# Holding 15 chunks instead of ten across a change of batch, and turning 16 chunks a batch by blocks

### What does this kernel compute?

```python
def _L0_conv_ref(X, pattern, Wq, bq, Wk, bk):
    pat_k = pattern @ Wk.T + bk
    qry = jnp.einsum('bnld,ed->bnle', X, Wq) + bq
    weight = jnp.einsum('kd,bnld->bnlk', pat_k, qry) / temperature   # sqrt(128)
    weight = jax.nn.softmax(weight, axis=3)
    return jnp.einsum('bnlk,kd->bnld', weight, pattern)

def _gn(v, G=32, eps=1e-5):
    g = v.reshape(B_, H_, W_, G, C_ // G)
    m = jnp.mean(g, axis=(1, 2, 4), keepdims=True)
    s = jnp.var(g, axis=(1, 2, 4), keepdims=True)
    return ((g - m) / jnp.sqrt(s + eps)).reshape(v.shape)

x = x + _L0_conv_ref(_gn(x), pattern, Wq, bq, Wk, bk)
```

### Which lines change?

The chunks held over a change of batch go from 10 to 15 (`HELD_FROM` from 8 to 7), so 35 chunks of a batch are loaded twice instead of 40. Before the first step ten chunks are still transposed ahead (`AHEAD_CHUNKS`). The loads into freed slabs stand in a table (`AHEAD_AT`) that puts 35 loads beside chunks 11 to 40, in place of one load beside each chunk from 7 to 46. Blocks are read up to 12 chunks ahead in place of 9, but not until 3 chunks before the reader that frees their buffer ends; the last batch keeps 9. Sixteen chunks of a batch are turned by blocks in place of 14 (in batch 0, where blocks begin at chunk 16, ten in place of eight); the last batch keeps its own pattern. The statistics follow one schedule in all batches, and it starts its second pair at step 44 in place of 30 (33 in the first batch).

```diff
--- before.py
+++ after.py
@@ -16,7 +16,7 @@
 SLABS = 10
 SLAB_BUFS = 5
 PAIRS = SLABS // 2
-HELD_FROM = 8
+HELD_FROM = 7
 CHUNKS = SLABS * SLAB_CHUNKS
 HELD = (SLABS - HELD_FROM) * SLAB_CHUNKS
 AGAIN = CHUNKS - HELD
@@ -33,17 +33,18 @@
 BLOCK = 32
 BLOCKS = P // BLOCK
 RAWS, LAST_RAWS = 3, 6
-READ_LEAD = 9
-
-TURNED = (2, 6, 8, 10, 12, 14, 16, 20, 25, 29, 33, 38, 42, 46)
+
+READ_LEAD, FREE_LEAD, LAST_READ_LEAD = 12, 3, 9
+
+TURNED = (3, 7, 9, 11, 13, 15, 17, 19, 21, 25, 29, 33, 37, 41, 45, 48)
 
 LAST_TURNED = (0, 2, 4)
 LAST_GROUPS = len(LAST_TURNED) * GROUP_CHUNK
 BLOCKS_FROM = 16
 
 
-TURNED_AHEAD = HELD * GROUP_CHUNK
-STATS_FROM_FIRST = (0, 33, 58, 83, 109, 134)
+AHEAD_CHUNKS = 10
+TURNED_AHEAD = AHEAD_CHUNKS * GROUP_CHUNK
 RING_READ_LEAD = 3
 HIGHEST = 3.0e38
 
@@ -54,8 +55,10 @@
 STORE_LAG = 7
 STORES = HELD + XBUFS
 
-STATS_FROM = (0, 30, 60, 85, 110, 134)
-AHEAD_FROM, AHEAD_FROM_FIRST = 7, 7
+STATS_FROM = (0, 44, 67, 89, 112, 134)
+
+AHEAD_AT = (11, 12, 13, 14, 14, 15, 15, 16, 17, 17, 18, 19, 20, 20, 21, 22, 23, 23, 24, 25,
+            26, 27, 28, 29, 30, 31, 32, 33, 34, 35, 36, 37, 38, 39, 40)
 SUM_AT, MEAN_AT, SQUARES_AT, MOMENTS_AT, SCALE_AT = 137, 139, 142, 144, 147
 POOL_VARIANCES_AT, POOL_SQUARES_AT, POOL_RSTD_AT = 133, 136, 141
 NORM_PE, NORM_DVE, NORM_POOL = 3, 9, 4
@@ -67,7 +70,8 @@
     assert C == P and K == P
     tokens = H * W_
     assert tokens == P * CHUNKS * CHUNK_T
-    assert SLABS == 2 * SLAB_BUFS and XBUFS + RAWS >= HELD
+    assert len(AHEAD_AT) == HELD_FROM * SLAB_CHUNKS
+    assert SLABS == 2 * SLAB_BUFS and XBUFS + RAWS >= AHEAD_CHUNKS
     CW = C // NG
     W1 = C + 1
     inv_sqrt_d = float(C) ** -0.5
@@ -209,7 +213,7 @@
         def raw_reader(n):
 
             if n < RAWS:
-                return XBUFS + n if XBUFS + n < HELD else -1
+                return XBUFS + n if XBUFS + n < AHEAD_CHUNKS else -1
             if n < first_last:
                 return by_blocks[n - RAWS]
             return by_blocks[n - LAST_RAWS] if n >= first_last + LAST_RAWS else -1
@@ -220,6 +224,15 @@
                 return w * GROUP_CHUNK + 2 * i - 7
             e = (block_number[w] - first_last) * GROUP_CHUNK + i
             return (B - 1) * STEPS + 1 + e * 5 * GROUP_CHUNK // LAST_GROUPS
+
+        def read_beside(n):
+
+            if n >= first_last:
+                return by_blocks[n] - LAST_READ_LEAD
+            return max(by_blocks[n] - READ_LEAD, by_blocks[n - RAWS] - FREE_LEAD if n >= RAWS else 0)
+
+        reads = [read_beside(n) for n in range(len(by_blocks))]
+        assert reads == sorted(reads)
 
 
         turns = {turn_step(w, i): (w, i) for w in by_blocks for i in range(GROUP_CHUNK)}
@@ -288,16 +301,14 @@
 
             def load_ahead(b, a):
 
-                at = a - (AHEAD_FROM if b else AHEAD_FROM_FIRST)
-                if at < 0 or at >= HELD_FROM * SLAB_CHUNKS:
-                    return
-                j, i = SLAB_BUFS + at // SLAB_CHUNKS, at % SLAB_CHUNKS
-                to = b + 1 + j // SLABS
-                if to >= B:
-                    return
-                if i == 0:
-                    wait_pair(b + 1, (j - SLAB_BUFS) // 2)
-                load_piece(to, j % SLABS, i)
+                for at in range(HELD_FROM * SLAB_CHUNKS):
+                    j, i = SLAB_BUFS + at // SLAB_CHUNKS, at % SLAB_CHUNKS
+                    to = b + 1 + j // SLABS
+                    if AHEAD_AT[at] != a or to >= B:
+                        continue
+                    if i == 0:
+                        wait_pair(b + 1, (j - SLAB_BUFS) // 2)
+                    load_piece(to, j % SLABS, i)
 
             def load_first(i):
 
@@ -325,8 +336,9 @@
                 wait_stored(w)
                 refill(w)
                 load_ahead(b, a)
-                if w + READ_LEAD in block_number:
-                    read_blocks(w + READ_LEAD)
+                for n, beside in enumerate(reads):
+                    if beside == w:
+                        read_blocks(by_blocks[n])
 
         @block.gpsimd
         def _(pool):
@@ -542,7 +554,7 @@
             def stats_due(b, k):
 
 
-                begin = STATS_FROM if b else STATS_FROM_FIRST
+                begin = STATS_FROM
                 if b + 1 >= B or k >= begin[PAIRS]:
                     return []
                 p = max(i for i in range(PAIRS) if begin[i] <= k)
```

### What does the profiler show before the change?

One profiled execution on the slowest core, in us unless ns is written; L12 is line 12 of the kernel. 1 busy time (PEld: TensorE's weight loads), 2 busy tenths in 40 slices (PEclk: granted clock), 3 DMA queues, 4 the chain that ended last, 5 costly groups with the idle time before them and its releaser, 6 DMA issues.

```text
span 2381.1 us, 71836 instructions
## 1 busy us (share of the span) xinstructions
PE 2301.0 (97%) x20608; PEld 2290.6 (96%) x20608; DVE 2158.5 (91%) x11324; ACT 2174.8 (91%) x6835; POOL 1227.1 (52%) x1240
## 2 busy tenths in 40 slices
PE   0699999999999999999999999999999999999999
PEld 0599999999999999999999999999999999999999
DVE  6899998999989998999989999899998999988887
ACT  0499999999999999999999999999999999999998
POOL 0155555555555555555555555555555555555555
PEclk9999999999999999999999999999999999999999
DMA  9899999999999999999999999999999999798997
GB/s 385 313 308 326 324 343 299 289 321 352 336 289 304 336 327 333 283 332 302 352 332 269 324 331 332 313 286 346 324 328 302 304 327 340 235 243 214 275 286 214
DMA packets 727841, 736.87 MB, mean 309 GB/s; under 512 B 583584, under 2 KB 584096, under 8 KB 727456
## 3 DMA queue, kind: packets, MB, share of 16 engines
q1 hardware_dynamic: 668992, 496.12, 70.9%
q10 hardware_dynamic: 58464, 236.15, 25.6%
HBM read 496.24 MB, written 235.93 MB: 307 GB/s over the span
## 4 chain that ended last, share of the span: by engine, by line
PE 95%; DVE 2%; DMA 2%; SPq 0%; issue 0%; POOL 0%; ACT 0%; DVEq 0%; ACTq 0%
PE mix_ps L689 34%; PE logit_ps L673 34%; PE turn_ps L682 16%; PE xT_ps L653 11%; DVE stats L464 2%; DMA slab<-in_x_dram 2%; SPq L253 0%; PE logit_ps L632 0%; DVE shift_sb L515 0%; PE logit_ps L639 0%; PE logit_ps L626 0%; ACT y_sb L397 0%; POOL spread L351 0%; POOL dev L349 0%; DVE shift_sb L524 0%
## 5 line engine op out<-in xcount | busy, mean ns | idle before, releaser
L375 POOL TENSOR_TENSOR x_sb<-x_sb,y_sb 128x384 f32<-128x384 f32 x959 | 962.3, 1004 | 836.2 <-ACT y_sb L397 835.9
L397 ACT ACTIVATE y_sb<-mix_ps,rsum 128x128 f32<-128x128 f32 x3597 | 1057.0, 369 | 69.1 <-DVE rsum L531 42.8
L515 DVE CUSTOM_DVE_ANT_0 shift_sb<-logit_ps,bias_sb 128x128 f32<-128x128 f32 x3600 | 895.7, 299 | 172.9 <-PE logit_ps L673 164.2
L689 PE MATMUL mix_ps<-pat_aug,prob_sb 128*128 128x129 f32 x7200 | 1002.2, 275 | 0.9 <-ACT prob_sb L410 0.8
L689 PEld LDWEIGHTS mix_ps<-pat_aug,prob_sb 128*128 128x128 f32 x7200 | 898.2, 192 | 2.1 <-ACT y_sb L397 1.2
L673 PE MATMUL logit_ps<-M_sb,xT_sb 128*128 128x128 f32 x4842 | 672.9, 275 | 0.0
L464 DVE BATCH_NORM_STATS2 stats<-slab 128x6 f32<-128x360 f32 x1280 | 652.4, 520 | 5.2 <-DMA slab<-in_x_dram 5.2
L410 ACT ACTIVATE prob_sb<-turn_ps 128x384 f32<-128x384 f32 x1200 | 607.9, 507 | 1.6 <-PE turn_ps L682 1.4
L673 PEld LDWEIGHTS logit_ps<-M_sb,xT_sb 128*128 128x128 f32 x4842 | 604.4, 192 | 0.0
L682 PE MATMUL turn_ps<-ident,shift_sb 128*128 128x128 f32 x3600 | 589.1, 273 | 0.0
L404 ACT ACTIVATE shift_sb<-shift_sb,low_sb 128x128 f32<-128x128 f32 x1200 | 484.9, 404 | 12.6 <-DVE low_sb L515 12.6
(11 more groups left out here) (58 smaller groups left out, 582.7 us busy)
## 6 DMA issues: line engine op xcount, KB each, us to landing
slab<-in_x_dram SPq DMA_DIRECT2D x400, 576.0 KB, 8.2
x_sb<-in_x_dram SPq DMA_DIRECT2D x320, 576.0 KB, 6.6
out_dram<-x_sb ACTq DMA_DIRECT2D x319, 576.0 KB, 6.0
raw_sb<-in_x_dram SPq DMA_DIRECT2D x368, 144.0 KB, 6.8
out_dram<-slab ACTq DMA_DIRECT2D x80, 576.0 KB, 4.8
slab<-in_x_dram SPq DMA_DIRECT2D x116, 144.0 KB, 5.8
out_dram<-x_sb ACTq DMA_DIRECT2D x1, 384.0 KB, 2.3
out_dram<-x_sb ACTq DMA_DIRECT2D x1, 192.0 KB, 2.5
```

Source lines behind the costliest of these rows:

```text
L375: pool.tensor_tensor(group_columns(g), group_columns(g), y_sb[:, g % DOUBLE, :], ALU.add).then_inc(added, 1)
L397: last = act.activation(tile(y_sb, g % DOUBLE, t), tile(mix_ps, g % BANKS, t, C, W1), ACT.Copy, scale=rsum[:, g % RING, t:t + 1])
L515: last = dve.tensor_tensor_reduce(tile(shift_sb, g % RING, t), tile(logit_ps, g % BANKS, t), bias_sb[:, :], 1.0, HIGHEST, ALU.add, ALU.min ...
L689: last = pe.matmul(tile(mix_ps, g % BANKS, t, W1, W1), tile(prob_sb, g % DOUBLE, t), pat_aug[:, :], start=True, stop=True)
```

### How long did it take before?

| | before |
|---|---|
| median of 3 runs | 2384.44 us |
| profiled execution, time | 2383.38 us |
| its span | 2381.1 us |
| TensorE busy | 2301.0 us (97%), 20608 instructions |
| VectorE busy | 2158.5 us (91%) |
| ScalarE busy | 2174.8 us (91%) |
| GpSimd busy | 1227.1 us (52%) |
| granted TensorE clock, mean | 0.999 |
| DMA moved | 736.87 MB, mean 309 GB/s, 727841 packets, 583584 of them under 512 B |
| DMA share of 16 engines | reads on q1 70.9%, stores on q10 25.6% |

### What happened to the run time?

Run time stayed within half a per cent, up by 0.4%.

The kernel after took 2392.85 us (median of 9 runs, 2389.75 to 2402.74) against 2384.44 us for the kernel before (median of 9 runs, 2382.15 to 2387.37): ratio 1.004, 95% interval 1.003 to 1.0051. It is slower by 0.4%, above the stated range.

The account below looks back on a forecast made before the run. TensorE was taken to bound the middle of the kernel, with DMA and VectorE almost without room. About half of the 14 us saving was expected: 2384.4 - 7 = 2377 us, range 2366 to 2391 us.

Parts of the forecast that it names:

- The step that removes work: On TensorE, 14 more chunks by blocks each drop 9 transposes, 1.0 us; 14 us in all, alone giving 2370 us.
- VectorE nearly full: Steps 44 to 134: about 20 more extra operations, about 10 us in some 171 us, fill VectorE almost wholly.
- half of the gain as the price of nearly full queues and a nearly full VectorE: Over the whole kernel, about half of the 14 us expected to remain, 7 us off 2384.4 us.
- the 10 us of gain in batches 1 to 5: Part of the gain in batches 1 to 5 that depends on whether a DMA share of 0.99 is a real limit.
- 2.6 us of transfers more a batch: DMA per batch: five loads away (-7.6 us), two block reads added (+10.2 us); 286 us of transfers against 284 us.
- The strongest way to the other side: Queues fall behind in batches 1 to 5, batches 287 to 288 us, about 2390 us; slower by over 0.2%: chance 0.20.

### Why was the prediction wrong?

**The main cause of the outcome: late transfers, brought about by turning 16 chunks a batch by blocks instead of 14.** The kernel took 2392.85 us, 8.4 us more than before. With everything else of the change in place and the 14 turned chunks of before, it took 2382.81 us, no slower than before (ratio 0.9995, 0.9985 to 1.0005), and TensorE waited for no transfer from 110 us on. The 16-chunk list takes 126 transposes off TensorE and adds two block reads a batch (a block read is the extra read of a turned chunk in 128-byte packets). TensorE then stood idle 11.6 us for ring loads (those that bring a chunk in for its computation) and 14.2 us in all. When half the bytes of 25 slab loads a batch (those that bring the next batch in for its statistics) were left out and nothing else was touched, the same 16-chunk kernel took 2375.78 us with no wait for a transfer. So the late transfers cost 17.1 us (2392.85 - 2375.78). The two lists differ in places as well as in number; the runs show what the list does as a whole.

**How a block read makes another load late.** One queue, SyncE's, issues all these loads, and it stands still while it issues a block read. The first two rows are summed over the issues in the traces, the third is SyncE's waits for stores before ring and slab loads:

| | before | the change with 14 turned | the whole change | the same, half loads |
|---|---|---|---|---|
| issuing one chunk's block reads, mean us | 8.1 | 8.8 | 10.9 | 7.4 |
| all of them, us | 742 | 810 | 1160 | 780 |
| SyncE's time to spare, us | 728 | 656 | 260 | 680 |

In the whole change 38 of 106 chunks held SyncE for more than 14 us, in the kernel before none of 92. The ring and slab loads that came due meanwhile then went out in one burst: in batch 1, those for four chunks in some 7 us. That an issue takes longer when the transfers before it are more, the run with fewer bytes shows: the same 106 chunks, 7.4 us each in place of 10.9.

What came late was the issue, more than the transfer. All the ring loads for which TensorE waited over 0.5 us, eight of them, were issued directly behind a block read and landed in 6.9 to 8.0 us, where the median of all ring loads is 7.6 us (6.6 before). The Trainium skill (DMA: Bandwidth & Descriptors, Queues, rings and completion order) says that on each DMA engine descriptors are consumed in the order of their ring; by this, a load waits for what was put into its queue before it. The trace agrees as far as it goes: from 376 to 2092 us the ring loads issued directly behind a block read, when SyncE had long been held, landed after 6.1 us in the median, and the others, most of them further back in a burst, after 10.0 us (before the change 6.2 and 7.1 us). Waiting behind the block read's own packets is not seen.

**The step that removes work: right.** Fourteen chunks off TensorE at 1.0 us each were to be worth 14 us. In the run with half loads, where no transfer was late, the kernel was 7.0 us faster than with 14 turned chunks (2375.78 against 2382.81), so half of the 14 us is real once the transfers are in time.

**VectorE nearly full: right, and it seems to have taken the half that the forecast allowed for everything.** In steps 53 to 80 of batch 3 of the run with half loads VectorE was busy 50.39 of 51.37 us, and the batch came out 1.2 us shorter than with 14 turned chunks in place of 2.0 (285.33 against 286.51 us). Most of the missing 0.8 us lies in two steps that took 2.3 us in place of 2.0, from 1061.67 to 1063.99 us and from 1073.03 to 1075.30 us. The first of them and the step behind it, by TensorE (start, us, what):

```profile
1061.67 0.49 PE L695 MATMUL turn_ps<-ident,shift_sb 128*128 128x128 f32 x3
...
1063.99 0.49 PE L695 MATMUL turn_ps<-ident,shift_sb 128*128 128x128 f32 x3
...
1065.99 0.49 PE L695 MATMUL turn_ps<-ident,shift_sb 128*128 128x128 f32 x3
```

The same two steps are slow in each of batches 1 to 5 of this run and of the whole change, and in none with 14 turned chunks. That VectorE is what holds them is read from its busy share; no run changed VectorE's work alone.

**The step that failed: half of the gain as the price of nearly full queues and a nearly full VectorE.** The forecast let the two together take 7 of the 14 us. With 14 turned chunks the kernel took 2382.81 us; from there the saving of 14 us, the 7.0 us of it that stayed lost with all transfers in time and the 17.1 us of late transfers make up the measured 2392.9 us. So the queues, which were to cost at most the 10 us of gain in batches 1 to 5, cost 17.1 us, and more than the gain. The forecast had worked them out as a sum: two block reads more at 5.1 us and five plain loads fewer at 1.51 us, 2.6 us of transfers more a batch. That sum was mis-sized, and it was the wrong gauge. A 128-byte packet took 13.2 ns in the mean, so a block read of 4608 of them took 3.8 us of the 16 engines; a packet of a plain load took 211 ns, so its 128 took 1.7 us (1.51 us is what a store takes). By these, two block reads more and five loads fewer are about 0.9 us less, not 2.6 us more. Over the kernel the packets of the read queue took 1663.8 us after (69.6% of 2390.6) against 1688.2 us before (70.9% of 2381.1). The transfers did not grow, and still loads came late.

What changed was when they could go. In steps 0 to 20 of batch 3 the DMA share fell from 0.99 to 0.82, because the slab loads no longer start there and fewer plain loads are left; from step 53 on it stood at 1.00 to 1.03, with SyncE hardly ever free. With 14 turned chunks the shares of steps 0 to 20 and 53 to 80 were 0.76 and 1.02 and nothing was late: that kernel was just inside the limit, and the 16-chunk list took it over. A mean share near 1 over a batch tells neither that the kernel before was at the limit (SyncE waited 728 us for stores in it) nor that the one after was safe.

**The strongest way to the other side came close, in part by luck.** It said that each batch becomes as long as its transfers, 287 to 288 us, that TensorE waits for loads and block reads, and about 2390 us. Measured: 288.3 us in batches 1 to 5, TensorE waiting for ring loads, 2392.85 us. But the batches were not as long as their transfers: in batch 3 the stretches times their shares are 283.8 us of transfers (285.8 before) in 289.3 us. The number rested on the mis-sized 2.6 us. This way was given a small chance, and the range ended just below what was measured.

**What a wait costs beside itself.** The longest wait for a ring load, 2.06 us, is followed by a stretch at the lower granted clock. TensorE in the kernel after (start, us, what, idle before it in brackets), and two windows there:

```profile
1126.89 0.64 PE L665 MATMUL xT_ps<-ident,x_sb 128*128 128x128 f32 x3 [2.06 <-DMA x_sb<-in_x_dram]
...
1130.55 0.54 PE L665 MATMUL xT_ps<-ident,x_sb 128*128 128x128 f32 x3
...
1132.59 0.49 PE L665 MATMUL xT_ps<-ident,x_sb 128*128 128x128 f32 x3
```

```profile
1128.00:1130.00 2.00, 2.00 (x11) 2.00 (x11) 1.14 (x8) 1.63 (x6) 0.74 (x1) 0.50 1.02 399
1124.00:1134.00 10.00, 7.93 (x57) 7.75 (x56) 6.37 (x32) 6.06 (x19) 3.22 (x4) 0.83 0.98 364
```

From 1128 to 1130 us the granted clock is 0.50, that is 1.2 GHz in place of 2.4 GHz. The step from 1126.89 to 1130.55 us took 3.66 us and the next 2.04 us, so this one wait cost about 1.6 us beside its own 2.06. The Trainium skill (TensorE: Matmul & The Clock Gate, Part 1: The HAM clock gate) says that the clock has only these two levels and follows how busy TensorE has been; the trace agrees. No such fall followed the other eight waits, the longest of them 1.8 us. The runs of this kernel spread over 13 us (2389.75 to 2402.74) where those before spread over 5 us; why is open, since only one was traced.

**What the other parts are worth.** The 16 turned chunks put alone on the kernel before took 2407.63 us; the rest of the change brings that down to 2392.85 us. All of that is the longer lead: with blocks read 9 chunks ahead the whole change took 2415.95 us, with block reads late by up to 5.2 us, so the held chunks and the new timetable without the lead made it worse. Spreading the 35 slab loads evenly over chunks 7 to 41 did not help: 2417.41 us, with the statistics waiting 26.0 us for slab loads. The cause that I held first, 15 slab loads beside ten chunks, is not enough by itself: with that crowding and 14 turned chunks nothing was late. What stays open is whether the idle DMA time in the first 20 steps could carry the two block reads; no run put loads there.

### What carries over to other kernels?

Where a kernel keeps its compute engine full with loads in the background, look at how long the issuing queue stands still and how much it still waits for buffers, stretch by stretch. Among the kernels whose ring loads decide, that slack told them apart (728, 656 and 680 us where none was late, 260 us where some were), and the mean DMA share did not (1.00 before and 0.98 after, from 948 to 1234 us). Slack alone is not enough: with 14 turned chunks and blocks read 9 chunks ahead SyncE had 730 us to spare, and blocks still came late, and the kernel took 2403.92 us; with 12 chunks of lead instead, and nothing else changed, they were in time. The strided reads in small packets were dear twice over: for their own time, and because they held the queue from which the other loads are issued, so what they saved on TensorE was lost as soon as one of those came late. A timetable in which every load has a deadline can't be judged by its sums: the transfers of a batch shrank here and the kernel became slower.

### What was not expected of the hardware?

Each of the four issues of one chunk's block reads took between 0.58 and 12.7 us of SyncE's time in the kernel after, and took less in the mean where other transfers were smaller; an issue is no fixed cost. In the traces a 128-byte packet took 13.2 ns of a DMA engine in the mean, so 576 KB in such packets took 3.8 us of the 16 engines, while a plain load of 576 KB took 1.7 us and a store of the same size 1.51 us. The Trainium skill (DMA: Bandwidth & Descriptors, Specifications) gives 512 B as the least size for line rate; the 128-byte packets here, more than twice as dear as plain loads, agree with it.
